# Reading a PSUM result where it lies, and four squares moved ahead of a copy

**Profiler page.** How to read it: one execution, slowest core, us unless ns; L and a number is a source line. 1 busy time by engine, 2 the same in 40 slices (tenths; PEclk the granted TensorE clock), 3 DMA queues, 4 the chain that set the end, 5 groups by cost and what they waited for, 6 DMA issues and landing times.

```text
span 2622.0 us, 35462 instructions; the slowest of 8 cores (2598.8 to 2622.0 us)
## 1 busy us (share of the span) xinstructions
PE 1605.0 (61%) x10928; PEld 899.8 (34%) x10928; DVE 1047.4 (40%) x2734; ACT 770.9 (29%) x1313; POOL 118.0 (5%) x217
## 2 busy tenths in 40 slices
PE   0354564544438035867757767757757767767767
PEld 0121221211213021534534534534534534534544
DVE  0466644444445124244244244343343343343343
ACT  0133356656654000221221221221222222222221
POOL 2111101111110000000000000000000000000000
PEclk9977777776779566988988988988988988988988
DMA  9866535556451870100100100100100010010000
GB/s 145 188 200 199 172 113 176 165 157 180 148 158 53 140 133 16 33 29 21 33 29 21 33 29 21 33 29 21 33 29 21 26 36 21 25 37 21 21 17 17
DMA packets 203595, 195.40 MB, mean 75 GB/s; under 512 B 160404, under 2 KB 160405, under 8 KB 203415
## 3 DMA queue, kind: packets, MB, share of 16 engines
q0 software_dynamic: 31200, 92.34, 12.8%
q1 hardware_dynamic: 157952, 67.18, 11.1%
q10 hardware_dynamic: 14264, 33.62, 3.4%
HBM read 117.55 MB, written 50.33 MB: 64 GB/s over the span
## 4 chain that ended last, share of the span: by engine, by line
PE 48%; DVE 14%; issue 9%; ACT 8%; DVEq 8%; DMA 7%; SPq 4%; POOL 1%; ACTq 1%; POOLq 0%
PE py L677 18%; PE py L718 17%; PE pqkv L578 6%; DMA wstg<-w 6%; PE patt L657 3%; DVEq L949 2%; DVEq L792 2%; SPq L309 2%; SPq L315 2%; DVE outbuf L1034 2%; DVEq L1041 1%; DVE kvtmp L833 1%; DVE xring L954 1%; ACT qhat L379 1%; DVE outbuf L1008 1%
## 5 line engine op out<-in xcount | busy, mean ns | idle before, releaser
L578 PE MATMUL pqkv<-wqkvp,h1T 128*128 128x512 bf16 x1536 | 394.1, 423 | 368.8 <-DVE qkvb L822 337.9
L718 PE MATMUL py<-z1T,w1p 128*128 128x256 bf16 x4096 | 478.9, 281 | 182.8 <-ACT h4buf L486 181.0
L677 PE MATMUL py<-w2p,h4buf 128*128 128x512 bf16 x2048 | 529.3, 391 | 33.7 <-DVE outbuf L1008 32.4
L718 PEld LDWEIGHTS py<-z1T,w1p 128*128 128x128 bf16 x4096 | 381.3, 100 | 281.0 <-issue 187.7
L578 PEld LDWEIGHTS pqkv<-wqkvp,h1T 128*128 128x128 bf16 x1536 | 161.0, 107 | 601.1 <-issue 460.9
L991 DVE TENSOR_TENSOR h4sq<-h4buf 128x128 bf16<-128x128 bf16 x1024 | 222.9, 225 | 283.3 <-PE psumSQ L686 251.7
L486 ACT ACTIVATE h4buf<-py,beta1c 128x256 bf16<-128x256 f32 x512 | 240.6, 473 | 227.3 <-PE py L718 226.8
L686 PE MATMUL psumSQ<-onesb,h4sq 128*128 128x1 bf16 x1024 | 167.8, 164 | 198.2 <-DVE h4sq L991 198.2
L1050 DVE CAST z1T<-pzT 128x128 bf16<-128x128 f32 x256 | 56.7, 284 | 559.2 <-PE pzT L698 558.8
L686 PEld LDWEIGHTS psumSQ<-onesb,h4sq 128*128 128x128 bf16 x1024 | 101.8, 99 | 334.2 <-issue 223.2
L683 PE MATMUL psumSQ<-onesb,h4buf 128*128 128x1 bf16 x1024 | 172.0, 168 | 0.0
(11 more groups left out here) (126 smaller groups left out, 1312.0 us busy)
## 6 DMA issues: line engine op xcount, KB each, us to landing
wstg<-w POOLq DMA_DIRECT2D x128, 512.0 KB, 6.3
xbufA<-x SPq DMA_DIRECT2D x32, 512.0 KB, 5.0
xbufB<-x SPq DMA_DIRECT2D x32, 512.0 KB, 3.5
out<-outbuf ACTq DMA_DIRECT2D x32, 512.0 KB, 2.7
h1scr<-h1buf ACTq DMA_DIRECT2D x32, 256.0 KB, 5.2
qhscr<-qhat ACTq DMA_DIRECT2D x32, 256.0 KB, 2.4
wqkvp<-wqkv POOLq DMA_DIRECT2D x8, 768.0 KB, 27.9
h1T<-h1scr SPq DMA_TRANSPOSE x256, 3.0
```

Source lines behind the costliest of these rows:

```text
L578: mm = te.matmul(out=pq[i % 4][:, :], lhsT=h1T[:, (g % 2) * 4096 + c * 512 + s * 128: (g % 2) * 4096 + c * 512 + (s + 1) * 128], rhs=wqkvp ...
L677: mm = te.matmul(out=py2[:, hh * 512:(hh + 1) * 512], lhsT=h4m, rhs=w2p[:, m * D + hh * 512:m * D + (hh + 1) * 512], start=(m == 0), stop= ...
L718: mm = te.matmul(out=py1[m % 2][:, :], lhsT=w1p[:, c * H + m * 128:c * H + (m + 1) * 128], rhs=z1T[:, c * 256:(c + 1) * 256], start=(c == ...
```

**Starting point.**

| | before |
|---|---|
| time, median of 2 runs | 2631.53 us (2628.7 to 2634.36) |
| profiled execution, its own time | 2623.59 us |
| span of the profiled core (slowest of 8) | 2622.0 us (2598.8 to 2622.0) |
| TensorE matmul busy | 1605.0 us, 61% |
| VectorE busy | 1047.4 us, 40% |
| ScalarE busy | 770.9 us, 29% |
| mean granted TensorE clock, by core | 0.833 to 0.837 of full speed |

**Reference program.**

```python
x = x + attn(layernorm(x), Wqkv, bqkv, Wout, bout)
# attn: qkv = x @ Wqkv + bqkv; q, k normalised to unit length
#       kv = sum over the tokens of k * v;  out = (q * kv) @ Wout + bout
x = x + ffn(layernorm(x), w1, b1, ln2, w2, b2)
# ffn:  h = layer_norm(x);  h = gelu(h @ ternary(w1).T + b1)     1024 -> 4096
#       h = layer_norm(h);  out = h @ ternary(w2).T + b2          4096 -> 1024
```

**Change tried.** The copy of `py2` into `outbuf` and its semaphore `bpy2` are removed; the multiply by the layer norm's factor reads `py2` itself. TensorE starts the second product of tile j when tile j-1 has signalled `bfin`, the end of its tail. In a pair's first tile, the squares of m = 0 to 3 are issued before the two evacuations of z1T and the other 28 after them.

```diff
@@ y2_tile
                 if j >= 1:
-                    te.wait_ge(bpy2.h, j)
+                    te.wait_ge(bfin.h, j)
                     te.wait_ge(bsumrd.h, j)
@@ dv_h4sq
-            def dv_h4sq(j):
+            def dv_h4sq(j, m0=0, m1=32):
                 p = j // 2
-                if j >= 2:
+                if m0 == 0 and j >= 2:
                     dv.wait_ge(bsq4.h, 32 * (j - 1))
-                for m in range(32):
+                for m in range(m0, m1):
@@ dv_tail
                 bsumrd.inc(dv.reduce_sum(out=stB[:, P + 9:P + 10],
                                          in_=psumSQ[:, 32:64], axis=AX.X))
-                dv.wait_ge(by2.h, j + 1)
-                if j >= 1:
-                    dv.wait_ge(bow.h, 16 * j)
-                bpy2.inc(dv.tensor_copy(out=outbuf[:, :], in_=py2[:, :]))
                 dv.drain()
...
                 dv.drain()
-                dv.scalar_tensor_tensor(out=outbuf[:, :], in0=outbuf[:, :],
+                dv.wait_ge(by2.h, j + 1)
+                if j >= 1:
+                    dv.wait_ge(bow.h, 16 * j)
+                dv.scalar_tensor_tensor(out=outbuf[:, :], in0=py2[:, :],
                                         scalar=stB[:, P + 12:P + 13],
                                         in1=beta2b[:, :], op0=ALU.mult,
                                         op1=ALU.add)
@@ order of a pair on VectorE
                 if j0 + 2 < NT:
                     dv_front(j0 + 2)
+                dv_h4sq(j0, 0, 4)
+                if j0 + 2 < NT:
                     zT_evac(j0 + 2, 0)
                     zT_evac(j0 + 2, 1)
-                dv_h4sq(j0)
+                dv_h4sq(j0, 4, 32)
                 dv_tail(j0)
```

More of the change, by code:

```diff
@@ L144, in build_program @@
     bvar2 = S("bvar2"); bsd2 = S("bsd2")
-    bfin = S("bfin"); bow = S("bow"); bpy2 = S("bpy2")
+    bfin = S("bfin"); bow = S("bow")
     esA = ExitStack()
@@ L1091, in build_program @@
         "bsumrd": NT, "by2": NT, "bvar2": NT, "bsd2": NT,
-        "bfin": NT, "bow": 16 * NT, "bpy2": NT,
+        "bfin": NT, "bow": 16 * NT,
         "bzt": 2 * NT, "bze": 2 * NT,
```

**Predicted.** It took TensorE to wait for a serial chain on VectorE; 38 us from 32 tails and 9 us from 15 pairs, off 2631.5 us, gave 2584 us, 8 times in 10 between 2568 and 2608 us.

**Effect.** Faster: a run takes 1.2% less time than it did.

The changed kernel takes 0.9876 of the time of before, with a 95% interval of 0.9839 to 0.9912: on 2631.5 us that is 32.6 us less (23 to 42). The profiled execution took 2595.59 us and its slowest core spans 2594.0 us, against 2622.0 us. VectorE is busy for 1014.6 us (1047.4 before), TensorE's matmuls for 1635.3 us (1605.0 before): the same 10928 matmuls were busy 30 us longer. Of these, 19.4 us lie in the 15 pairs of tiles ahead of the last (1080.8 against 1061.4 us) and 11.5 us in stage A, which the change does not touch and which took only 1.5 us longer.

A forecast was written before the change was run, and what follows sets the result against it.

The forecast's parts named there:

- The sum: 32 tails at 1.2 us are 38 us, 15 pairs at 0.6 us are 9 us; 2631.5 - 47 gives 2584 us.
- The step that failed: Behind TensorE's waits in a pair: the clock should stay about as it is, since the waits shrink by a tenth only.
- The copy's term: VectorE's serial chain in each tile's tail: removing the copy out of py2 shortens it by about 1.2 us, 38 us in all.
- The squares' term: Start of a pair's first tile: four squares put ahead remove 0.61 us of TensorE's idle time, 9 us over 15 pairs.
- The later release of TensorE: Second product: TensorE waits for bfin, up to 2.3 us, inside the existing wait for the second tile's first square.
- The rival forecast of 2690 us: Wait for bfin not covered: 6.6 us after the copy's end, 16 times, 106 us less 47; slower by over 2%: 0.02.

**Why the prediction was right on the waits and wrong on the clock.**

**The sum.** The forecast was 2584 us, 47 us less than before; measured were 32.6 us less (23 to 42), ratio 0.9876. What the sum put in held: the waits shrank by 2.9 us a pair where it had 3.0. What it left out failed: it put the cost of the clock at nothing, and the clock cost 1.2 us a pair, 18 us in 15 pairs. The 47 us less these 18 us are 29 us, inside what was measured; two thirds of the gain arrived.

**The main cause: the granted clock took back 1.2 of the 2.9 us that each pair of tiles lost from its waits.** A pair takes 98.9 us before the change, not the some 70 us given ahead of the prediction (71.1 us is what the matmuls are busy in it). Parts of these 98.9 us became shorter by 1.08 us (wait for the first GELU), 1.00 us (wait for the second tile's first square) and 0.83 us (first step of the first tile's second product), 2.9 us in all. But the 30 steps behind the first wait took 28.5 instead of 27.8 us, and the 31 steps behind the second 17.2 instead of 16.8 us, with matmuls of the same count and shape. The granted clock in these stretches was 0.90 to 0.93 instead of 0.94, and 0.83 or 0.91 in turn from pair to pair instead of 0.89. TensorE comes out of either wait at half the clock (1.2 GHz), and when it comes out 1 us sooner, the return to the full clock (2.4 GHz) does not come 1 us sooner. In the mean of 14 pairs it worked 3.3 and 3.6 us at half the clock behind the two waits before, and 4.8 and 4.5 us after. That is 2.5 us more a pair at half the clock, which costs half of it, 1.2 us: the whole of what is missing. So the period fell from 98.9 to 97.1 us, 15 periods give 26 us, and the last pair, whose second tile had no such loss, another 3.3 us; the profiled spans differ by 28.0 us, as stage B began 1.5 us later in the run of the changed kernel.

**What shows it.** Held at full clock by matmuls of no use in both waits, the kernel before needs 95.5 us for a pair and the changed kernel 92.7 us: 2.8 us difference, nearly the whole 2.9, against 1.7 us without them. With these matmuls in both waits the changed kernel took 2541.7 to 2547.3 us and the kernel before 2595.2 and 2604.3 us. And each half of the change alone was swallowed: the copy's removal, with the later release of TensorE, made 0.998 of before (0.9955 to 1.0005), the squares alone 0.9989 (0.9973 to 1.0006), while both together made 0.9876. Their sum would have been 0.997. Alone, each left the period at 98.9 us, with its own saving in the waits and an equal loss in work at the lower clock; for the copy it was mostly 1.4 us in the first tile's second product, which ran at 0.90 instead of 1.00.

The Trainium skill, "TensorE: Matmul & The Clock Gate", section "What's actually happening", says that the hardware which sets the clock runs freely and does not start anew with the kernel, so that the point of return depends on where the work falls against it. The traces agree: in the changed kernel the wait for the square, 1 us shorter than before, was followed by 3.0 us of work at the half clock in one pair (2295.4 to 2298.4 us, clock 0.50) and by 5.9 us in the pair ahead of it.

**The step that failed** was the sentence that the clock after the waits would stay about as it is, since the waits shrink by a tenth only. It put the clock's part of the sum at nothing, and it was 1.2 us a pair. It judged the loss by the length of the wait. What counts is the instant at which work resumes against the instant at which the full clock is granted again, and the second did not follow the first. The full clock came back behind the middle wait 99.0 us after it had come back in the pair ahead, from the second pair to the 15th, in the kernel before and in the kernel with either half of the change; with the whole change the distance was 95.6 and 99.0 us in turn, 97.1 us in the mean. The period went with it: 98.9 us each time, and then 97.1 us. The trace of the kernel before held the warning, work at 0.50 behind each wait of 12 us.

**The copy's term** was 1.2 us a tail, and it was 1.0 to 1.1 us. The copy's removal brought 1.15 us: the small operation behind the reductions starts 0.27 us behind the last reduction's start, where it had started 1.42 us behind. But the multiply that now reads PSUM starts 0.37 us behind the operation ahead of it, where it had started 0.23 us behind. Its own length was as forecast, 1.28 us (1.29 us from SBUF).

**The squares' term** was 0.6 us a pair, read from TensorE's idle time ahead of the square's matmul, and it was 0.83 us: the step m = 0 fell from 1.31 to 0.48 us, as the next step could start at once behind the matmuls of this one. Together these two terms were nearly right, 2.9 us a pair against 3.0 (two tails at 1.2 us and 0.6 us); the copy's term was too large by about what the squares' term was too small, which is luck.

**The later release of TensorE**, from the end of the copy to the end of the tail, costs nothing, as forecast. With it as the only edit the kernel took 0.9984 of before (0.9951 to 1.0017). The tail ends 6 us ahead of the second tile's first square, and though the wait for the tail's end is 9 us long there, the clock behind the whole wait was 0.89 with and without it. The rival forecast of 2690 us, that this wait would be exposed, is refuted by the same run (its 6.6 us from the copy's end to the tail's end are 6.7 us by the rows).

**What stays open.** The two halves broke the 98.9 us period only when taken together, and the traces show that the instants of the clock's return then came 95.6 us apart in every other pair. Why they did so with 2.9 us saved and not with 2.1 us is not shown: no run varied the saving in small steps, and the instants of the clock's changes were read and not controlled.

**What to carry to other kernels.**

Where TensorE comes out of a wait at half its clock, price a shorter wait by what the work behind it does, not by the wait alone: read the granted clock of the stretch behind each wait, and be ready to keep nothing of the saving (as with either half here), a part of it (as with both) or all of it (as with the waits filled). A part of a change that measures as nothing alone is not shown to be worthless: here two such parts made 1.2% together, so judge them in the trace by the waits that they shorten. A release that comes later costs nothing as long as a longer wait covers it, and the order of the other engine's instructions says whether it does.

**What was not expected of the hardware.**

The period of a pair behaves as if it were held by the clock's own instants: 98.9 us in the kernel before, with 0.8 us taken out of a pair's idle time and with 2.1 us taken out of it, where the full clock came back every 99.0 us; and only with 2.9 us taken out did it fall, to a mean of 97.1 us, with longer and shorter pairs in turn (97.4 and 97.1 us in two neighbouring ones).

Matmuls that compute nothing of use made the kernel faster: filling the waits brought 27 to 36 us to the kernel before (2595.2 and 2604.3 us against 2631.5 us) and took the changed kernel to 0.9683 of the unfilled kernel before, 3.2% less. The mean granted clock of the profiled cores rose from 0.83 to 0.89 in the kernel before and from 0.82 to 0.90 in the changed one. Even so the filled kernel before dropped to the half clock in 5 of the 14 pairs from the second to the 15th, on the core shown (its fillers left up to 2.7 us of the middle wait open, against 1.5 us in the changed kernel); whether the open rest is the cause was not tried.
